# Block scales copied between places in SBUF, and loads and GpSimd work put in another order, in a fused attention and FP4 feed-forward kernel on eight cores

## What was changed

Six things are changed. All 12 slices of scales are now copied by transfers from the split halves in SBUF to their 16 partitions each, also in SBUF; the workspace in DRAM, the selecting matrix, PE's spreading matmuls and ACT's copies of their sums are gone. The q weights are loaded ahead of x of sequence 1, and DVE takes the statistics of sequence 1 after the low half of the q weights. The low halves of x tiles 2 and 3 move from POOL to DVE. On POOL the split of the scales comes after the low half of x tile 1. The codes of slices 4 and 5 are issued ahead of the store of q and k. DVE moves v out of PSUM before it makes weight slice 1, and on POOL the low half of the output weights and the sum of x and the output bias (128x1024) come after the last low half of the hidden tiles and not among them. The removed declarations (`SPREAD`, `pick`, `ws_scales`, four semaphores) are left out of the diff.

```diff
@@ -199,16 +193,6 @@
 
         block = ctx.enter_context(nc.Block())
 
-        def scale_there(s):
-
-            if s < SPREAD:
-                return scale_kept, 2 * (s + 1)
-            return scale_in[s % SCALE_SLOTS], (s // SCALE_SLOTS + (s % SCALE_SLOTS >= SPREAD)) * 16
-
-        def spread_banks(s):
-
-            return (bProj[2:4], bV)[s]
-
         def x_tokens(group):
 
             return slice(group * P, (group + 1) * P) if group < 2 else slice(T, 2 * T)
@@ -259,6 +243,10 @@
                 sp.dma_start(xs[:, 2 * b:2 * b + 2, :], x[2 * b:2 * b + 2].rearrange("a p c -> p a c"))\
                     .then_inc(x_in[b], 16)
 
+            def load_w(third, loaded):
+                cols = slice(third * C, (third + 1) * C)
+                sp.dma_start(wqkv_in[:, :, cols], qkv_wT[:, :, cols]).then_inc(loaded, 16)
+
             def load_codes(s):
                 if s >= CODE_SLOTS:
                     sp.wait_ge(bits_ready, s - CODE_SLOTS + 1)
@@ -269,8 +257,8 @@
                 if s >= SCALE_SLOTS:
                     sp.wait_ge(w_high, s - SCALE_SLOTS + 1)
                     sp.wait_ge(w_low, s - SCALE_SLOTS + 1)
-                s0 = ws_scales[0, 0, s, 0, :]
-                src = bass.AP(s0.tensor, s0.offset, [[2 * NW, P // 8], [0, 8], [1, 2 * SW]])
+                rows = P // 16 * SLICES
+                src = sc16[s:rows:SLICES].rearrange("a p n -> a (p n)").unsqueeze(1).broadcast_to([P // 16, 16, 2 * SW])
                 sp.dma_start(scale[:, s % SCALE_SLOTS, :, :].rearrange("p s n -> p (s n)"), src)\
                     .then_inc(scale_in[s % SCALE_SLOTS], 16)
 
@@ -304,35 +292,32 @@
             load_x(0)
             sp.dma_start(sc[:, :], scales.rearrange("a (s n) -> (a s) n", n=SW)).then_inc(scales_in, 16)
             sp.dma_start(idh[:, :], id_f16).then_inc(idh_in, 16)
+            load_w(0, wqk_loaded[0])
             load_x(1)
-            for third in range(2):
-                cols = slice(third * C, (third + 1) * C)
-                sp.dma_start(wqkv_in[:, :, cols], qkv_wT[:, :, cols]).then_inc(wqk_loaded[third], 16)
+            load_w(1, wqk_loaded[1])
             load_codes(0)
             sp.dma_start(qb[:, :], qkv_b).then_inc(qb_in, 16)
             sp.dma_start(emb_sb[:, :], emb).then_inc(emb_in, 16)
-            sp.dma_start(wqkv_in[:, :, 2 * C:3 * C], qkv_wT[:, :, 2 * C:3 * C]).then_inc(wv_loaded, 16)
+            load_w(2, wv_loaded)
             load_codes(1)
             sp.wait_ge(scale_split, 4)
-            for twin in range(2):
-                sp.dma_start(ws_scales[:, twin].rearrange("a s p n -> a s (p n)"),
-                             sc16[:, :, :].rearrange("r p n -> r (p n)")).then_inc(scales_out, 16)
+            load_scales(0)
+            load_scales(1)
             load_codes(2)
+            load_scales(2)
+            sp.dma_start(mask_sb[:, :], masks[:, P:]).then_inc(const_in, 16)
             sp.dma_start(vb[:, :], v_b.partition_broadcast(P)).then_inc(const_in, 16)
-            sp.dma_start(mask_sb[:, :], masks[:, P:]).then_inc(const_in, 16)
-            sp.wait_ge(scales_out, 2 * 16)
-            load_scales(2)
             load_codes(3)
             load_scales(3)
+            load_codes(4)
+            load_codes(5)
             sp.wait_ge(qk_high, 1)
             store_stack(0, 0)
             sp.wait_ge(qk_low[0], 2)
             store_stack(0, 1)
             load_stack(0, 0)
             load_stack(0, 1)
-            load_codes(4)
             load_scales(4)
-            load_codes(5)
             sp.wait_ge(qk_high, 2)
             store_stack(1, 0)
             sp.wait_ge(qk_low[1], 1)
@@ -402,37 +387,25 @@
                 nc.gpsimd.memset(ks[y * SIDE + 32:(y + 1) * SIDE, :, :, :].bitcast(F32), TWO_ONES).then_inc(ks_filled, 1)
                 pool.wait_ge(ks_filled, y + 1)
             rstd_of_x(0)
-            pool.wait_ge(idh_in, 16)
-            for s in range(SPREAD):
-                rows = P // 16 * SLICES
-                nc.gpsimd.tensor_copy(pick[0:rows, s, :].rearrange("p (a k) -> p a k", k=16),
-                                      idh[0:rows, s:rows:SLICES].unsqueeze(2).broadcast_to([rows, P // 16, 16]))\
-                    .then_inc(pick_ready, 1)
+            low_of_x(1)
             split_scales()
-            low_of_x(1)
             rstd_of_x(1)
             pool.wait_ge(qb_in, 16)
             nc.gpsimd.tensor_scalar(qbs[:, :], qb[:, :], WSA, None, ALU.mult).then_inc(qb_scaled, 1)
-            low_of_x(2)
-            low_of_x(3)
             low_of_first_k()
             for n in range(NTILES):
                 if n == 0:
                     low_of_second_qk()
                 if n >= 1:
                     low_of_inter(n - 1)
-                if n == 13:
-
-                    pool.wait_ge(wo_high, 1)
-                    nc.gpsimd.tensor_tensor(wo[:, :, 1, :], wo_in[:, :, :], wo[:, :, 0, :], ALU.subtract).then_inc(wo_low, 1)
-                if n == 11:
-
-                    pool.wait_ge(ob_in, 16)
-                    for tt in range(SUB):
-                        pool.wait_ge(x_low[tt], 1)
-                    nc.gpsimd.tensor_tensor(xs[:, :, :], xs[:, :, :], ob[:, :].unsqueeze(1).broadcast_to([P, SUB, C]),
-                                            ALU.add).then_inc(xres_ready, 1)
             low_of_inter(NTILES - 1)
+            pool.wait_ge(wo_high, 1)
+            nc.gpsimd.tensor_tensor(wo[:, :, 1, :], wo_in[:, :, :], wo[:, :, 0, :], ALU.subtract).then_inc(wo_low, 1)
+            pool.wait_ge(ob_in, 16)
+            for tt in range(SUB):
+                pool.wait_ge(x_low[tt], 1)
+            nc.gpsimd.tensor_tensor(xs[:, :, :], xs[:, :, :], ob[:, :].unsqueeze(1).broadcast_to([P, SUB, C]),
+                                    ALU.add).then_inc(xres_ready, 1)
             low_of_att(0)
             low_of_att(1)
             low_of_att(2)
@@ -466,12 +439,6 @@
             def high_of_inter(n):
                 act.wait_ge(inter_ready, n + 1)
                 nc.scalar.activation(inter16(n, 0), inter32(n), ACT.Copy).then_inc(inter_high, 1)
-
-            def keep_scale(s):
-
-                act.wait_ge(scale_spread, s + 1)
-                for part in range(2):
-                    nc.scalar.activation(scale[:, s, part, :], spread_banks(s)[part][:, :], ACT.Copy).then_inc(scale_kept, 1)
 
             def keep_shT(b):
                 act.wait_ge(shT_ready, b + 1)
@@ -515,10 +482,8 @@
             high_of_wqkv(1, wqk_high)
             keep_xT(1, 0)
             keep_xT(1, 1)
-            keep_scale(0)
             act.wait_ge(wv_loaded, 16)
             high_of_wqkv(2, wv_high)
-            keep_scale(1)
             keep_xT(2, 0)
             keep_xT(2, 1)
             high_of_qk(0)
@@ -615,7 +580,7 @@
                 nc.vector.tensor_scalar(val[:, s % 2, :, :], top, CODE_MASK, None, ALU.bitwise_and).then_inc(val_ready, 1)
 
             def high_of_weights(s):
-                dve.wait_ge(*scale_there(s))
+                dve.wait_ge(scale_in[s % SCALE_SLOTS], (s // SCALE_SLOTS + 1) * 16)
                 dve.wait_ge(val_ready, s + 1)
                 nc.vector.tensor_tensor(W[:, :, 0, slice_cols(s)], val[:, s % 2, :, :].bitcast(F16),
                                         scale[:, s % SCALE_SLOTS, 0, :].unsqueeze(1).broadcast_to([P, 2, SW]), ALU.mult)\
@@ -710,18 +675,20 @@
 
             stats_of_x(0)
             moments_of_x(0)
-            stats_of_x(1)
             high_of_x(0)
             all_of_x(0)
             high_of_x(1)
+            all_of_x(1)
             low_of_x(0)
-            all_of_x(1)
+            low_of_wqkv(0, wqk_high, 1, wqk_low)
+            stats_of_x(1)
             moments_of_x(1)
-            low_of_wqkv(0, wqk_high, 1, wqk_low)
             low_of_wqkv(1, wqk_high, 2, wqk_low)
             for tt in range(2, SUB):
                 high_of_x(tt)
+            for tt in range(2, SUB):
                 all_of_x(tt)
+                low_of_x(tt)
             code_bits(0)
             code_values(0)
             dve.wait_ge(emb_in, 16)
@@ -736,11 +703,11 @@
             rope(1, 1)
             code_bits(1)
             code_values(1)
-            high_of_weights(1)
-            low_of_weights(1)
             dve.wait_ge(const_in, 2 * 16)
             keep_v(0)
             keep_v(1)
+            high_of_weights(1)
+            low_of_weights(1)
             for n in range(NTILES):
                 if n in (SHIFT0, SHIFT1):
                     shift(n // SHIFT1)
@@ -796,16 +763,6 @@
                               stop=stop and n == len(terms) - 1, skip_group_check=True)
                 return last
 
-            def spread_scale(s):
-
-                if s == 0:
-                    pe.wait_ge(scale_split, 4)
-                rows = P // 16 * SLICES
-                pe.wait_ge(pick_ready, s + 1)
-                for part in range(2):
-                    last = mm(spread_banks(s)[part][:, :], pick[0:rows, s, :], sc16[:, part, :], start=True, stop=True)
```

(14 more changed lines are left out.)

## What the kernel has to compute

```python
xn = _layernorm(x)                                  # x: 16 sequences x 256 tokens x 256
# attention: 16 heads of 16
qkv = xn @ qkv_w.T + qkv_b                          # q, k, v
q, k = _rope(q), _rope(k)                           # x * emb
attn = softmax(where(causal, q @ k.T / 4, -inf))
att = (attn @ v) @ out_w.T + out_b
# feed-forward, weights as 4-bit codes with one scale for 32 of a row
Wg, Wu, Wd = (dequant_nvfp4(codes, scales) ...)     # 256 <-> 2048
gate, up = xn @ Wg.T, xn @ Wu.T
ffn = (gelu_tanh(gate) * up) @ Wd.T
out = x + att + ffn
```

## Where the time went without the edit

| | |
|---|---|
| time, median of 2 runs | 120.28 us (119.18 to 121.39) |
| the profiled execution: its own time, its span | 118.68 us, 116.5 us |
| spans of the eight cores | 115.5 to 116.5 us |
| busy share of the span: PE, DVE, ACT, POOL | 91%, 79%, 45%, 36% |
| PE busy in 0 to 8.19, 8.19 to 15.73, 15.73 to 28.93 us | 5.89, 5.24, 11.89 us |
| DVE busy in the same stretches | 3.44, 7.47, 13.03 us |
| PE busy in 28.93 to 45, 45 to 60, 60 to 75, 75 to 90 us | 15.39, 15.00, 14.04, 14.34 us |
| granted PE clock in each of these stretches | 1.00 |
| low half of a tile of x (128x256): on DVE, on POOL | 0.42 us, 0.67 to 0.79 us |
| normalisation of x (L578), DVE, four of them | 1.74 us |
| split of the scales, POOL (L378); low half of the output weights, POOL (L427) | 1.15 us, 1.16 us |
| q projection of sequence 0 starts on PE; of sequence 1 | 11.31 us; 15.74 us |
| first down projection matmul starts | 75.30 us |

### Profiler output for the unedited kernel

One profiled execution on the slowest core, in us unless ns is written; L12 is line 12 of the kernel. 1 busy time (PEld: TensorE's weight loads), 2 busy tenths in 40 slices (PEclk: granted clock), 3 DMA queues, 4 the chain that ended last, 5 costly groups with the idle time before them and its releaser, 6 DMA issues.

```text
span 116.5 us, 2281 instructions; the slowest of 8 cores (115.5 to 116.5 us)
## 1 busy us (share of the span) xinstructions
PE 105.7 (91%) x858; PEld 60.3 (52%) x858; DVE 92.2 (79%) x182; ACT 51.9 (45%) x93; POOL 41.8 (36%) x40
## 2 busy tenths in 40 slices
PE   5946979995997999999999699997999999999991
PEld 2313968541443444444444244464655566989980
DVE  5449999999999999999999999999799742203041
ACT  5337935520634442223435224779469853231310
POOL 7665605430734455444429338071000000402200
PEclk9999999999999999999999999999999999999999
DMA  2699769535796356877036930000000000000022
GB/s 57 190 268 310 190 97 208 205 95 136 116 209 263 106 141 148 148 189 235 7 91 82 307 72 0 0 8 0 6 0 6 0 0 0 6 0 0 6 88 92
DMA packets 10691, 11.88 MB, mean 102 GB/s; under 512 B 1368, under 2 KB 6936, under 8 KB 10680
## 3 DMA queue, kind: packets, MB, share of 16 engines
q1 hardware_dynamic: 10680, 11.74, 39.7%
HBM read 9.73 MB, written 1.97 MB: 100 GB/s over the span
## 4 chain that ended last, share of the span: by engine, by line
PE 58%; DVE 25%; issue 8%; DMA 5%; SPq 1%; ACT 1%; DVEq 0%
PE bank L795 24%; PE bank L986 17%; DVE bits L605 6%; DMA xs<-in_x 5%; PE bank L935 4%; DVE W L626 4%; PE bank L884 3%; PE bank L876 3%; PE bank L915 3%; DVE qk_space L635 3%; DVE x_space L578 3%; DVE W L620 2%; PE bank L956 2%; DVE mx L660 2%; DVE w_space L596 2%
## 5 line engine op out<-in xcount | busy, mean ns | idle before, releaser
L795 PE MATMUL bank<-xT,W 128*128 128x512 f16 x192 | 43.9, 379 | 1.3 <-DVE inter L679 1.3
L392 POOL TENSOR_TENSOR W<-inter,W 128x512 f16<-128x512 f32 x16 | 22.1, 1384 | 29.2 <-ACT W L468 29.2
L795 PEld LDWEIGHTS bank<-xT,W 128*128 128x128 f16 x192 | 18.6, 98 | 22.3 <-DVE inter L679 1.8
L986 PE MATMUL bank<-W 128*128 128x256 f16 x192 | 24.7, 273 | 0.0
L463 ACT ACTIVATE gel<-bank 128x512 f32<-128x512 f32 x16 | 9.6, 598 | 24.8 <-PE bank L795 24.8
L986 PEld LDWEIGHTS bank<-W 128*128 128x128 f16 x192 | 17.6, 98 | 4.2 <-issue 1.9
L660 DVE TENSOR_REDUCE mx<-bank 128x2 f32<-128x512 f32 (+1 forms) x24 | 15.4, 683 | 0.0
L486 ACT ACTIVATE qk_space<-bank 128x512 f32<-128x512 f32 x24 | 13.1, 597 | 4.5 <-DVE bank L687 4.5
L468 ACT ACTIVATE W<-inter 128x512 f16<-128x512 f32 x16 | 10.0, 626 | 8.8 <-DVE inter L679 8.7
L605 DVE TENSOR_SCALAR bits<-code 128x512 int32<-128x512 int32 x24 | 12.8, 574 | 0.0
L687 DVE TENSOR_TENSOR bank<-bank,mask_sb 128x256 f32<-128x256 f32 (+1 forms) x24 | 11.1, 516 | 1.8 <-PE bank L915 1.7
(11 more groups left out here) (73 smaller groups left out, 104.5 us busy)
## 6 DMA issues: line engine op xcount, KB each, us to landing
code<-in_codes SPq DMA_DIRECT2D x12, 256.0 KB, 6.1
scale<-ws_scales SPq DMA_DIRECT2D x10, 256.0 KB, 6.5
stack<-qk_space SPq DMA_DIRECT2D x4, 256.0 KB, 5.5
w_space<-in_qkv_wT SPq DMA_DIRECT2D x3, 256.0 KB, 5.6
ks<-stack SPq DMA_DIRECT2D x12, 64.0 KB, 2.6
qs<-stack SPq DMA_DIRECT2D x12, 64.0 KB, 2.6
xs<-in_x SPq DMA_DIRECT2D x2, 256.0 KB, 4.3
out<-res SPq DMA_DIRECT2D x4, 128.0 KB, 1.7
```

Source lines behind the costliest of these rows:

```text
L392: nc.gpsimd.tensor_tensor(inter16(n, 1), inter32(n), inter16(n, 0), ALU.subtract).then_inc(inter_low, 1)
L795: last = mm(dst, lhs(a, pl), rhs(a, pr), start=start and n == 0, stop=stop and n == len(terms) - 1, skip_group_check=True)
L986: last = mm(out_sums(s4, tail), inter16(n, pl)[:, s4 // 2, (s4 % 2) * P:(s4 % 2 + 1) * P], W[:, par, pr, cols], start=n == 0 and s4 % 2 == ...
```

## Expected

PE was taken to work almost without a gap after 20.99 us, the opening to be bound by DVE. Terms -0.4 - 1.0 + 0.4 - 0.96 + 1.2, about -0.8 us, gave 119.4 us, range 117.4 to 121.2.

## Timing with the edit

The kernel now needs 1.0% more time.

The changed kernel takes 120.78 us (median of 17 runs) against 119.19 us for the kernel before (median of 16). The ratio is 1.010, with a 95% interval of 1.0068 to 1.0132: the kernel became 1% slower.

A forecast was written before the change was run, and what follows sets the result against it.

The forecast's parts named there:

- 0.4 us for the wait for the stacked q and k: At the first scores: of the 1.0 us gained by moving v first, about 0.4 us may be lost waiting for q and k.
- The scale copies themselves: Scale copies into the slots: the scales have eight us until needed, so the copies should not be waited for.
- The forecast's way to the other side: SBUF copies land late, hold slice 0 or the q and k store 2 us or more; full POOL collision; about 122 us.
- The opening, where DVE no longer waits for x of sequence 1: Opening, bound by DVE: sequence 0 normalised about 1.9 us sooner, most of it given back; 0.4 us gained.
- The VectorE product of weight slice 1 that a POOL subtraction held up: At 22.52 us, before the first hidden tile: with v moved out of PSUM first, products meet less POOL work; 1.0 us gained.
- POOL's two operations moved to the end: PE's 0.96 us gap after the bits at 61.87 us goes; bits at 80.73 us held some 1.9 us, 1.2 us lost.

## Review

### Why the prediction was wrong

**The main cause.** The change issues the codes of slices 4 and 5, two loads of 256 KB that nothing needs for some time, right ahead of the store of q and k. With these two put back behind the row loads and all the rest of the change kept, the kernel takes 117.23 us, 0.985 of the kernel before, where the changed kernel (120.78 us) has 1.010; with these two alone put ahead in the kernel before, it takes 124.76 us, not 118.85. In the changed kernel the store takes 6.3 us (median of eight cores) instead of 4.4, the rows of q and k land later, and PE stands idle for 1.3 to 3.2 us ahead of the first scores, where its matmuls had not waited at all. On part of the cores the granted clock then falls to 0.5, the level of 1.2 GHz, for 3.4 us, and twelve matmuls take 4.44 us instead of 2.75. The time is that of the slowest of eight cores, so it is enough that one of them pays.

**How the loss divides.** By the ratios the two loads cost 2.5% of 119.2 us, 3.0 us. With eight matmuls on zeros ahead of the wait, which shorten no wait, the kernel takes 118.80 us, a ratio of 0.997 and not 1.010. So about 1.6 us of the loss is the clock, and about 1.4 us the wait itself. The ratios are uncertain by 0.3 to 0.4% each, and the split rests on the matmuls having no other effect. The profile of the changed kernel bears it out: from the first scores to the end the two cores that fell to the low clock behind the wait take 1.7 us longer than the other six (85.3 against 83.6 us). The Trainium skill, "TensorE: Matmul & The Clock Gate", section "HAM oscillation — how this bites in real kernels", describes a kernel in which TensorE starts at the low clock behind each wait for a DMA. By that rule the wait would be paid twice; the trace agrees on the slowest core, where 2.55 us of idle time were followed by 1.69 us lost to the clock, and not on another, where 3.15 us of idle time were followed by full clock.

**The step that failed: the loads ahead of the store, and 0.4 us for the wait for the stacked q and k.** The forecast asked when the copies of the scales are needed, and not what stands behind the loads that are moved; the two loads of codes have no term in its sum. It allowed 0.4 us for the wait for q and k, which came to 1.3 to 3.2 us (median 2.5), and it put the clock at nothing. With the two loads put back behind, the wait has a median of 0.4 us (0 to 1.5), so the 0.4 us fit the change without them. The profile before held the hint: the DMA engines were 61% busy between 15.73 and 28.93 us, and the store already took 3.1 to 5.0 us. The Trainium skill, "DMA: Bandwidth & Descriptors", section "Queues, rings and completion order", says that each DMA engine consumes the descriptors of a ring in ring order; by that rule a store is not taken up before the loads issued ahead of it on the same queue. The runs agree: 4.4 us or 6.3 us, by whether the two loads stand ahead. Whether it is their place in the queue alone or also the DMA engines' time was not separated: no run put the store on another queue.

**The scale copies themselves.** That they are not waited for was right. The forecast's way to the other side, that copies reading each row 16 times from SBUF would hold the store by 2 us, had the size (1.9 us) and the wrong transfer: with the same transfers read from DRAM the store took 7.9 us (median, one run) and the first scores came 2.0 us later.

**The opening, where DVE no longer waits for x of sequence 1: 0.4 us gained by the forecast.** Right in kind and half the size: the first hidden matmul starts at 19.8 us instead of 20.6 (medians of the six and the seven cores at full clock until then), 0.8 us.

**The VectorE product of weight slice 1 that a POOL subtraction held up: 1.0 us gained by the forecast.** Right: it takes 1.29 to 1.42 us instead of 2.43, and PE's gap at the first hidden tile is 0.5 us instead of 1.3, which is 0.8 us.

**POOL's two operations moved to the end: 0.96 us gained and 1.2 us lost by the forecast.** The mechanism was right, and the loss was mis-sized. The bits at 80 us were held for 1.7 us (2.44 against 0.75; forecast 1.9), but down projections and values kept PE busy through most of it: between 78.92 us and its end core 1 needs 0.5 us more than before. So the move gains some 0.5 us. With it undone the kernel took 120.52 us, a ratio of 1.010 like the changed kernel's: the ratios don't resolve half a us.

**The sum.** The forecast's terms add up to -0.76 us, from 120.28 us to 119.5 and not 119.4. The 120.28 us are the middle of two executions, 119.18 and 121.39; sixteen give 119.19. The measured 120.78 us lies 1.4 us above the forecast and inside its range of 117.4 to 121.2 us; what was wrong is the direction, a gain of some 0.7% where the kernel lost 1.0%. Without the main cause the direction is right, and the gain larger: 1.8 us. On the cores that kept full clock in the opening it can be followed (medians, the kernel with the two loads behind against the kernel before): 1.5 us gained in the opening and at the first hidden tile, 0.7 us of it lost again to the wait for q and k, 0.5 us gained between first and second scores, where PE had waited 0.67 us for VectorE and mostly no longer does, and 0.5 us behind them. The forecast had no term for the third of these.

### What to carry to other kernels

On one queue the place of a load is a cost for what stands behind it. Before a load without urgency is issued early, look for the next transfer on the critical path and put it behind that one, even where the queue seems to have room. Where TensorE has to wait for a transfer, look at the granted clock of the stretch that follows: here a few matmuls without a use in the wait gave back about half of what it cost. When a change consists of several parts, undo each by itself: here a gain of 1.8 us was hidden behind two lines that cost 3.0 us.

### What was not expected of the hardware

- The same two loads cost 3.0 us in the changed kernel and 5.9 us in the kernel before, where scales come from DRAM. With them the cores spread: the first scores start between 31.7 and 36.6 us, while in the kernel before all eight lie between 30.6 and 31.6. Why some cores were served so much later was not tried.
- Copies of 256 KB from SBUF to SBUF, each row read 16 times, delay a store behind them less than the same transfers from DRAM: 6.3 against 7.9 us (medians, one run for the latter).
- How long PE waited did not tell on which core the clock would fall: 2.28 and 2.55 us were followed by 0.5, 2.76 and 3.15 us were not. In the opening, too, cores 2 and 3 of the changed kernel fell to 0.5 at 12 to 15 us, which did not make them late: both end before the slowest (116.6 and 115.9 us of 117.6), as they had to wait for q and k anyway (2.41 and 1.26 us). The kernel before has one core that fell there, at 11 to 14 us.
